# Cross-attention and FP4 feed-forward: sums of the probabilities and the weight quantiser moved among GpSimd, VectorE and ScalarE

## What was changed

In group 0 each step of the quantiser stands earlier in the plan: ScalarE's magnitudes of item h come after the first exponential of head h and not after the second, VectorE's codes and the next scales come at the second pair of scores of head h and not at the head's end, and GpSimd does a head's half sums after the values and next ratios, not ahead of them. In group 1 GpSimd sums three heads in place of two, and VectorE one in place of two. The first addition of VectorE's last head in groups 1 to 3 goes to the place of that head's second pair of scores, ahead of the K part that follows; the two others stay at the group's end, now ahead of all the early maxima instead of between them. The last quarter of the low part of the next context is made by VectorE, after the early maxima of group 0, and no longer by GpSimd; the waits on `ctx_lo_ready` are split accordingly.

```diff
--- before.py
+++ after.py
@@ -537,7 +537,7 @@
         const_ready, bk_loaded = sem("const_ready"), sem("bk_loaded")
         ctx_loaded, ctx_hi_ready = sem("ctx_loaded"), sem("ctx_hi_ready")
 
-        ctx_lo_ready, first_odd_ready = sem("ctx_lo_ready"), sem("first_odd_ready")
+        ctx_lo_ready, ctx_lo_dve = sem("ctx_lo_ready"), sem("ctx_lo_dve")
         piece_done, k_hi_ready, k_split, v_ready = (sem("piece_done"), sem("k_hi_ready"),
                                                     sem("k_split"), sem("v_ready"))
         k_stacked = [sem(f"k_stacked{i}") for i in range(G)]
@@ -559,7 +559,7 @@
         HALF = NCH // 2
         PAIRS = HG * HALF
 
-        POOL_HEADS, DVE_HEADS = (HG, 2, 3, 3), (0, 2, 1, 1)
+        POOL_HEADS, DVE_HEADS = (HG, 3, 3, 3), (0, 1, 1, 1)
         K_DMAS, Q_DMAS, M_DMAS = 3 * HG, 3, 2
         AHEAD = 3
         FIRST_PIECES = 2 * AHEAD
@@ -588,7 +588,7 @@
 
         def ctx_lo_count(b, c):
 
-            return b * KC + (c + 1) - KC // 2
+            return b * (KC - 1) + (c + 1) - 1
 
         def dve_sums_count(b, g, h):
 
@@ -639,7 +639,8 @@
 
                 if g == 0:
 
-                    sp.wait_ge(ctx_lo_ready, ctx_lo_count(B - 1, KC - 1))
+                    sp.wait_ge(ctx_lo_ready, ctx_lo_count(B - 1, KC - 2))
+                    sp.wait_ge(ctx_lo_dve, 2 * B + 2)
                     sp.dma_start(wo_raw, woT.rearrange("(c p) n -> p c n", p=P)
                                  ).then_inc(wo_loaded, 16)
 
@@ -699,8 +700,8 @@
                      for g in range(G)]
                 if not last:
 
-                    sp.wait_ge(ctx_lo_ready, snap(ctx_lo_count(b, KC - 1)))
-                    sp.wait_ge(first_odd_ready, KC // 2)
+                    sp.wait_ge(ctx_lo_ready, snap(ctx_lo_count(b, KC - 2)))
+                    sp.wait_ge(ctx_lo_dve, snap(b * 2 + 4))
                     sp.dma_start(ctx_raw[:, :, :], ctx_v[bass.ds(next_b, 1)].rearrange(
                         "b p c s -> p (b c) s")).then_inc(ctx_loaded, 16)
                 for g in range(G):
@@ -748,7 +749,7 @@
 
             def split_ctx(b):
 
-                for c in (0, 2) if isinstance(b, int) and b == 0 else range(KC):
+                for c in (0, 2) if isinstance(b, int) and b == 0 else range(KC - 1):
                     pool.wait_ge(ctx_hi_ready, b * KC + (c + 1))
                     nc.gpsimd.tensor_tensor(ctx_lo[:, c, :], ctx_raw[:, c, :],
                                             ctx_hi[:, c, :].bitcast(F32), ALU.subtract
@@ -782,10 +783,10 @@
                 quant.ratios(pool, b * W_BATCH, 0, wt[:, 0, :], 512)
                 wait(pool, pv_done, b * G)
                 for h in range(HG):
-                    half_sums(b, h)
                     quant.values(pool, b * W_BATCH + h, h % 2, wt[:, h, :], 512)
                     if h + 1 < W_BATCH:
                         quant.ratios(pool, b * W_BATCH + (h + 1), (h + 1) % 2, wt[:, h + 1, :], 512)
+                    half_sums(b, h)
                 if not last:
                     split_ctx(b + 1)
                 for g in range(1, G):
@@ -857,7 +858,7 @@
                             nc.scalar.activation(probs[:, h, 2 * cp * SQ:2 * (cp + 1) * SQ],
                                                  score_banks[(HALF * h + cp) % 2][0:CH, 0:2 * SQ],
                                                  ACT.Exp, scale=SCORE_SCALE).then_inc(probs_ready, 1)
-                            if g == 0 and cp == 1:
+                            if g == 0 and cp == 0:
                                 quant.magnitudes(act, b * W_BATCH + h, wt[:, h, :], 512)
                         elif op == "fill":
                             n, kind, k, quarter = at
@@ -901,7 +902,15 @@
                     dve.wait_ge(ctx_hi_ready, c + 1)
                     nc.vector.tensor_tensor(ctx_lo[:, c, :], ctx_raw[:, c, :],
                                             ctx_hi[:, c, :].bitcast(F32), ALU.subtract
-                                            ).then_inc(first_odd_ready, 1)
+                                            ).then_inc(ctx_lo_dve, 2)
+
+            def split_ctx_end(b):
+
+                c = KC - 1
+                dve.wait_ge(ctx_hi_ready, b * KC + (c + 1))
+                nc.vector.tensor_tensor(ctx_lo[:, c, :], ctx_raw[:, c, :],
+                                        ctx_hi[:, c, :].bitcast(F32), ALU.subtract
+                                        ).then_inc(ctx_lo_dve, 2)
 
             def maximum(V, h, t):
                 if h == 0 and t == 0:
@@ -990,20 +999,20 @@
                             if kind == "K" and quarter == KC - 1:
                                 k_lo((g + AHEAD) % G, side(g, n, last), k,
                                      b * (2 * G) + (2 * (g + AHEAD) + k + 1))
-                        elif op == "head" and g == 0:
+                        elif op == "scores" and g > 0 and at == [HG - 1, 1]:
+                            head_sums(b, g, HG - 1, 0)
+                        elif op == "scores" and g == 0 and at[1] == 1:
                             h = at[0]
                             quant.codes(dve, b * W_BATCH + h, wt[:, h, :], 512)
                             if h + 1 < W_BATCH:
                                 quant.scales(dve, b * W_BATCH + (h + 1), (h + 1) % 2, wt[:, h + 1, :], 512)
-                        elif op == "head" and POOL_HEADS[g] <= at[0] < HG - 1:
-                            for part in range(2):
-                                head_sums(b, g, at[0], part)
-
-                    for part in range(2):
-                        if g > 0:
-                            head_sums(b, g, HG - 1, part)
-                        if has_early(g, last):
-                            early_maxima(b * G + (g + 2), (range(1), range(1, EARLY))[part])
+
+                    if g > 0:
+                        head_sums(b, g, HG - 1, 1)
+                    if has_early(g, last):
+                        early_maxima(b * G + (g + 2), range(EARLY))
+                    if g == 0 and not last:
+                        split_ctx_end(b + 1)
 
             batches(dve.Fori, batch)
 
@@ -1045,11 +1054,13 @@
             def context_ready(b, c):
                 if isinstance(b, int) and b == 0:
                     if c % 2:
-                        pe.wait_ge(first_odd_ready, c // 2 + 1)
+                        pe.wait_ge(ctx_lo_dve, c + 1)
                     else:
                         pe.wait_ge(ctx_lo_ready, c // 2 + 1)
+                elif c < KC - 1:
+                    pe.wait_ge(ctx_lo_ready, ctx_lo_count(b, c))
                 else:
-                    pe.wait_ge(ctx_lo_ready, ctx_lo_count(b, c))
+                    pe.wait_ge(ctx_lo_dve, b * 2 + 4)
 
             def project_k(g, bank, hh, c):
                 k0, keys = K_HALVES[hh]
```

## The program it belongs to

```python
def fp4_quant_dequant(x):                       # blocks of 16 along the last dim
    xb = x.reshape(shape[:-1] + (shape[-1] // BLOCK, BLOCK))
    scale = jnp.max(jnp.abs(xb), axis=-1, keepdims=True) / 6.0
    scale = jnp.maximum(scale, jnp.float32(1e-12))
    xn = xb / scale
    idx = jnp.searchsorted(_MID, jnp.abs(xn))
    q = _GRID[idx] * jnp.sign(xn) * scale
    return q.reshape(shape)

def _L0_xattn_ref(q, k, v, wq, bq, wk, bk, wv, bv, wo, bo):
    qh, kh, vh = (proj(q, wq, bq), proj(k, wk, bk), proj(v, wv, bv))
    scores = jnp.einsum('bhqd,bhkd->bhqk', qh, kh) / jnp.sqrt(jnp.float32(D_K))
    probs = jax.nn.softmax(scores, axis=-1)
    ctx = jnp.einsum('bhqk,bhkd->bhqd', probs, vh)
    ...
    return concat @ wo.T + bo

x = x + _L0_xattn_ref(_layernorm(x, axis=-1), ctx_1024, ctx_1024, ...)
x = x + _L0_ffn_ref(_layernorm(x, axis=-1), w_gate, w_up, w_down)      # three fp4_linear, silu
```

## Baseline

| what | value |
|---|---|
| time before, median of 3 runs | 1148.27 us (1147.83 to 1149.69) |
| the profiled execution | 1144.86 us |
| its span | 1143.1 us |
| TensorE busy in matmuls | 1043.1 us (91%) |
| VectorE busy | 804.7 us (70%) |
| GpSimd busy | 536.7 us (47%) |
| ScalarE busy | 517.2 us (45%) |
| granted TensorE clock, mean | 0.972 |

### One profiled run, no edit

How to read it: one execution, slowest core, us unless ns; L and a number is a source line. 1 busy time by engine, 2 the same in 40 slices (tenths; PEclk the granted TensorE clock), 3 DMA queues, 4 the chain that set the end, 5 groups by cost and what they waited for, 6 DMA issues and landing times. The chain is left out here.

```text
span 1143.1 us, 21074 instructions
## 1 busy us (share of the span) xinstructions
PE 1043.1 (91%) x7004; PEld 873.6 (76%) x7004; DVE 804.7 (70%) x1232; ACT 517.2 (45%) x964; POOL 536.7 (47%) x435
## 2 busy tenths in 40 slices
PE   5977999999999999998999998388999999999996
PEld 5876777777777887777777776276888888888885
DVE  7946687677776876877777876588666666666643
ACT  4432554554654655545556445354333333333321
POOL 4011755764656647547657456424333334333311
PEclk9988999999999999999999998699999999999998
DMA  8566265264453562643535517611111122211000
GB/s 286 179 189 171 54 169 142 80 167 110 123 161 97 164 164 75 162 117 99 163 96 150 148 42 256 219 39 46 56 56 65 56 68 69 67 61 56 28 19 28
DMA packets 93213, 128.48 MB, mean 112 GB/s; under 512 B 13680, under 2 KB 52976, under 8 KB 93168
## 3 DMA queue, kind: packets, MB, share of 16 engines
q1 hardware_dynamic: 93168, 127.90, 38.8%
HBM read 63.53 MB, written 27.23 MB: 79 GB/s over the span
## 5 line engine op out<-in xcount | busy, mean ns | idle before, releaser
L911 DVE TENSOR_REDUCE mx<-max_banks 112x1 f32<-112x752 f32 x256 | 233.4, 934 | 71.6 <-PE max_banks L1018 71.3
L857 ACT ACTIVATE probs<-score_bank 125x448 f32<-125x448 f32 x384 | 203.3, 542 | 96.6 <-PE score_bank L1039 92.9
L1039 PE MATMUL score_bank<-qstack,kstack 98*125 98x224 f32 x768 | 152.2, 286 | 1.9 <-ACT probs L857 1.1
L1018 PE MATMUL max_banks<-kstack,qstack 96*112 96x376 f32 x512 | 133.5, 357 | 19.6 <-ACT v_sb L881 11.3
L1039 PEld LDWEIGHTS score_bank<-qstack,kstack 98*125 98x125 f32 x768 | 131.3, 190 | 21.1 <-ACT probs L857 7.3
L95 PE MATMUL gu_banks<-w_hi,yT_hi 128*128 128x512 f32 (+1 forms) x336 | 126.0, 375 | 2.8 <-DVE raw_buf L1514 2.8
L97 PE MATMUL gu_banks<-w_hi,yT_lo 128*128 128x512 f32 (+1 forms) x336 | 124.8, 371 | 0.0
L768 POOL TENSOR_TENSOR half_sum<-probs 125x448 f32<-125x448 f32 x64 | 73.9, 1154 | 98.4 <-ACT probs L857 98.4
L1018 PEld LDWEIGHTS max_banks<-kstack,qstack 96*112 96x112 f32 x512 | 78.8, 179 | 46.9 <-issue 24.2
L760 POOL TENSOR_TENSOR half_sum<-probs 125x672 f32<-125x672 f32 x32 | 57.5, 1795 | 94.2 <-ACT probs L857 94.2
L147 POOL TENSOR_TENSOR code_h<-raw_buf,ninv_h 128x1408 f32<-128x1408 f32 x14 | 37.8, 2698 | 127.1 <-DVE ninv_h L139 127.1
(11 more groups left out here) (134 smaller groups left out, 2383.5 us busy)
## 6 DMA issues: line engine op xcount, KB each, us to landing
kstack<-kT_hi SPq DMA_DIRECT2D x256, 93.8 KB, 2.2
raw_buf<-ctxT SPq DMA_DIRECT2D x8, 1500.0 KB, 7.0
kstack<-kT_lo SPq DMA_DIRECT2D x128, 93.8 KB, 2.2
qstack<-q_s SPq DMA_DIRECT2D x96, 112.0 KB, 2.3
w_s<-w_T SPq DMA_DIRECT2D x33, 256.0 KB, 2.2
wt<-w_items SPq DMA_DIRECT2D x8, 1024.0 KB, 5.5
early_w<-w_s SPq DMA_DIRECT2D x4, 1024.0 KB, 7.7
late_lo<-w_s SPq DMA_DIRECT2D x5, 768.0 KB, 6.8
```

The lines of the kernel that those rows point to most:

```text
L857: nc.scalar.activation(probs[:, h, 2 * cp * SQ:2 * (cp + 1) * SQ], score_banks[(HALF * h + cp) % 2][0:CH, 0:2 * SQ], ACT.Exp, scale=SCORE_ ...
L911: nc.vector.reduce_max(mx[:, 2 * h + t:2 * h + t + 1], max_banks[0:QT, t, :, 0:KH], AX.XY).then_inc(max_ready, 1)
L1018: last = nc.tensor.matmul(max_banks[0:QT, t, s, 0:KH], qstack[0:96, g, h, t * QT:(t + 1) * QT], kstack[0:96, g, h, k0:k0 + KH], start=True ...
L1039: last = nc.tensor.matmul(score_banks[(HALF * h + cp) % 2][0:CH, k * SQ:(k + 1) * SQ], kstack[0:STACK, g, h, c * CH:(c + 1) * CH], qstack[ ...
```

## Measured

Change in run time: -1.2%.

The changed kernel takes 1133.13 us (median of 4 runs, 1132.55 to 1136.91); the kernel before took 1148.05 us (median of 4, 1144.6 to 1149.69). The medians are 14.9 us apart. The ratio is 0.988, with a 95% interval of 0.986 to 0.9899: 1.2% faster. The profiled execution took 1133.28 us, with a span of 1131.5 us (1143.1 before).

A forecast was written before the change was run, and what follows sets the result against it. TensorE was taken to set the attention stage's pace. Gains of 17.5 us (sums) and 5 us (eviction) make 22.5, less 3 for returning waits: 1148.3 - 19.5, about 1129 us, 8 times in 10 between 1121 and 1141.

The forecast's parts named there:

- two of its waits touch the change: Attention stage: TensorE idles 17.5 us for VectorE's last head sums (groups 1, 3) and 11.3 us for ScalarE's V eviction (group 0).
- The 17.5 us of waiting for VectorE's head sums: Ends of groups 1 and 3, 16 waits: all 17.5 us expected back, provided GpSimd keeps up.
- waits that come back: Allowance of 3 us taken off the 22.5 us gain, for waits that partly return in another place.
- VectorE's last sum runs about 1.5 us earlier: Groups 1 to 3: last head begins before the K part, runs before the early maximum; 1.5 us exceeds the 1.1 us mean wait.
- The wait for the V eviction: End of group 0: earlier magnitudes let ScalarE's eviction start sooner, 0.65 us off each 1.45 us wait, about 5 us in all.
- GpSimd is just in time with a third head: Group 1: third head costs 3.1 us, context quarter returns 1.8, moved values about 1; ends near 459.6, TensorE's products about 460.9.
- ScalarE's stalls for ratios: Slower case: 1.2 us four times per batch entry delay TensorE, GpSimd late in group 1; costs about 30 us, near 1156; slower: 0.05.

## Review

### Why the prediction was right in its time and wrong in where the time came from

The forecast was 1129 us with a range of 1121 to 1141, and 1133.13 us was measured. The change has four parts: the steps of the weight quantiser stand earlier in group 0 of each batch entry (the quantiser's shift), GpSimd sums a third head in group 1, VectorE sums its last head in a new order, and VectorE makes a quarter of the context's low part. Lengths of groups are distances between ScalarE's copies of the finished products, in the middle batch entries.

The main cause of the 14.9 us is the quantiser's shift in group 0: put alone into the kernel before, it gives 1135.37 us, and with it undone and all else of the change kept, the time is 1145.15 us, which can't be told from that before (ratio 0.9994, 0.9975 to 1.0013). Which of its three steps does it, no run shows. The forecast gave it 5 us of 22.5.

- *TensorE sets the pace, and two of its waits touch the change.* Right. All of the traced gain lies between the first and the last copy of products.
- *The 17.5 us of waiting for VectorE's head sums come back.* This is the step that failed. The waits did fall, to 1.0 us, but the time didn't follow. Without the quantiser's shift the other parts together took 77.42 - 76.93 = 0.49 us off a batch entry, 3.9 us in all; on top of it they took 76.20 - 75.53 = 0.67 us, 5.4 in all. The new order put the sums ahead of all early maxima, so TensorE, passing the sums sooner, stood 8.0 us for maxima (1.2 before); groups 0 and 2, which begin behind such an end, became 0.8 and 0.6 us longer, against 0.85 us won in group 3 and 1.0 in group 1. The forecast had set 3 us aside for waits that come back; with the first maximum put ahead of VectorE's last two additions again, those groups lose the 0.8 and 0.6 us, and the kernel takes 1128.12 us.
- *VectorE's last sum runs about 1.5 us earlier.* Right in group 1, half of it in group 3. Counted from the copy before it, the sum of group 1 was ready at 15.43 us before and at 13.90 after, that of group 3 at 13.76 and 12.97; the waits had been 1.69 and 0.7 us, so it was enough in both. It might have been more, as the additions grew longer: moved forward, they run beside more of GpSimd's. VectorE's instructions by form, 200 to 660 us (busy us, mean ns), before:

```profile
L925 DVE TENSOR_TENSOR half_sum<-probs 125x448 f32<-125x448 f32 x24 | 20.4, 852 | 0.0
L930 DVE TENSOR_TENSOR half_sum<-half_sum,probs 125x448 f32<-125x448 f32 x24 | 18.8, 784 | 0.2
...
L933 DVE TENSOR_TENSOR half_sum<-half_sum 125x224 f32<-125x224 f32 x24 | 11.1, 464 | 0.8
```

and after:

```profile
L934 DVE TENSOR_TENSOR half_sum<-probs 125x448 f32<-125x448 f32 x18 | 20.3, 1130 | 8.7 <-ACT probs L858 8.7
L939 DVE TENSOR_TENSOR half_sum<-half_sum,probs 125x448 f32<-125x448 f32 x18 | 16.7, 930 | 1.7 <-ACT probs L858 1.7
...
L942 DVE TENSOR_TENSOR half_sum<-half_sum 125x224 f32<-125x224 f32 x18 | 13.3, 738 | 0.6
```

  A head's three additions take 2.80 us in place of 2.10 us; those of 18 heads keep VectorE busy for the same 50.3 us as those of 24 did. With VectorE's old order and the third head still on GpSimd they take 2.06 us, so it is the place that lengthens them.
- *The wait for the V eviction (ScalarE's copy of the last piece of the V projection) gives 0.65 us of 1.45, 5 us in all.* The wait was nearly right (1.45 to 0.63 us, 6.6 us in sum), and so was its cause: the eviction no longer stands behind magnitudes that wait for GpSimd. What was mis-sized is what the shift is worth. It also shortens group 1 (by 0.39 us alone, by 0.6 us with the rest), where the forecast counted it only as help for GpSimd. In the kernel before GpSimd began splitting the next context 1.51 us ahead of the copy that ends group 0 (445.47, 446.98), with the shift alone 2.22 us (439.84, 442.06), and GpSimd's last sum of group 1, queued behind that, was ready 1.0 us earlier (11.28 us behind the copy, 12.32 before). VectorE begins its maxima of group 1 0.4 us behind that copy in both kernels, yet its last sum, which TensorE waits for, was ready 0.39 us earlier (15.04, 15.43 before). In between it is mainly its instructions beside GpSimd's additions that differ in length, so the gain likely comes from how the two fall together; no run sets that apart.
- *GpSimd is just in time with a third head.* Right, but with 0.13 us to spare (its last sum was ready at 453.33 us, TensorE came at 453.46), where the forecast had 1.3 (459.6 against 460.9). The values moved ahead gave the 1 us expected. The quarter of the context handed over gave 1.0 us and not 1.8, since the three that GpSimd kept took 6.09 us, and all four had taken 7.07. The third head cost about 3.4 us and not 3.1: the last sum was ready at 14.64 us behind the copy with three heads and four quarters, at 11.28 with the shift alone. It had little weight for the time: with two heads left on VectorE it is 1132.76 us, with the context part back on GpSimd 1133.71 us, with VectorE's old order 1131.67 us. A third head on GpSimd and VectorE's new order are two remedies for the same late sum; either serves, and both together give no more.
- *ScalarE's stalls for ratios don't reach TensorE.* Right: TensorE waited 1.2 us for exponentials, 1.1 before, and ScalarE 8.8 us for ratios, 9.3 before.

The total came near by luck, since two errors went against each other: about 10.6 us too much for the sums (17.5 - 3 expected, 3.9 found) and 6.2 us too little for the quantiser (5 expected, 11.2 found on top of the rest; both found values are eight times the difference for a batch entry).

### What to carry to other kernels

A wait that vanishes from the list is not time won: look at the distance between two fixed events on each side of it, because the engine that was late may only have put its next duty later. When one engine owes another two results close together, ask when both are ready, and not only the one that is asked for first. Here TensorE asks for the sums and right behind them for a maximum. Made in that order, from 12.07 us behind the copy on, they were both ready at 14.75 us in group 1; with the first maximum ahead of the last two additions they were ready at 14.30, since the second addition then took 0.61 us in place of 1.05 beside GpSimd's. The kernel took 1128.12 us then, 5 us less. And of a change with four parts, try each one alone or undone before crediting it: here one made most of the gain, two did the same work twice, and one moved a wait.

### What the runs showed of the hardware

**VectorE and GpSimd slow each other down.** An addition of 125x448 float32 on VectorE took 0.61 us at best and up to 1.57 us while GpSimd was adding; the addition of 125x224 took 0.39 us alone and 0.74 us at each place after the change where GpSimd's last addition ran beside it. In the kernel with the quantiser's shift undone, VectorE's quarter of the context (128x750) took 1.56 us where it takes 0.93 us with the shift; GpSimd was at its own quarters in both, so how the two fall together counts as well. GpSimd was slowed too: its second addition of 125x448 took 1.15 us on average with the quantiser's shift alone and 1.25 us with the whole change, and its quarters of the context 2.03 us each with VectorE's own quarter beside them, 1.77 without. VectorE's row maxima, whose input lies in PSUM, took 0.88 to 0.94 us at every place. The Trainium skill ("SBUF — State Buffer", "Who interferes with whom") says that a VectorE instruction with two inputs in SBUF contends with a GpSimd instruction that reads SBUF, since its second input comes through a shared read port; the durations here agree with that. So work taken off the path on one of these engines can lengthen work on the other, and it matters which additions stand beside each other.

**The granted clock fell once, shortly after a 1.45 us wait.** In one of the middle batch entries of the kernel before, the granted clock fell about 1.3 us after the end of TensorE's wait for the V eviction; in between TensorE was busy with four matmuls for the maxima and the first of the 48 products with V. The window in question (us, busy of PE, PEld, DVE, ACT, POOL, granted clock, DMA share, GB/s):

```profile
364.00:368.00 4.00, 3.82 (x40) 2.39 (x44) 2.57 (x4) 3.30 (x5) 3.50 (x3) 0.68 0.22 50
```

and TensorE's timeline there:

```profile
364.18 0.93 PE L1018 MATMUL max_banks<-kstack,qstack 96*112 96x376 f32 x4 [1.45 <-ACT v_sb L881]
365.05 4.16 PE L1165 MATMUL side_bank<-probs,v_sb 125*32 125x224 f32 x48
```

The 48 products took 4.16 us where they take 2.48 at the full clock of 2.4 GHz, so the clock was at its lower level of 1.2 GHz for part of them, and that group 0 took 33.54 us and not 31.85. Of these 1.7 us group 1 behind it gave 0.96 back (15.26 us in place of 16.22), as VectorE's sum had meanwhile caught up and was waited for 0.84 us and not 1.69. The five other middle batch entries of that trace have the same wait without such a drop, and so have those of the trace with the quantiser's shift undone; in the middle batch entries of the kernels with the shorter wait of 0.6 us none was seen. So that the wait brought the drop about is not shown.

In the timed runs the kernels with the longer wait had mean clocks of 0.964 to 0.973 and went from 1144.6 to 1151.08 us (before) and from 1142.99 to 1151.41 us (with the shift undone), those with the shorter one had 0.968 to 0.976 and spread over 1.6 to 5.4 us in four runs each. Such drops may be part of why the shift alone gained 3 to 5 us more than its shorter groups add up to, but the one in the trace cost 0.8 us in its batch entry, and no run set them apart: that part stays open.
